# Grouped attention with scores from three float32r products, values held per head, and key tiles in six steps

### Which function is being tuned?

```python
q = (hidden_states @ Wq).reshape(B, S, N_HEADS, HEAD_DIM)
k = (encoder_hidden_states @ Wk).reshape(B, S_enc, N_KV_HEADS, HEAD_DIM)
v = (encoder_hidden_states @ Wv).reshape(B, S_enc, N_KV_HEADS, HEAD_DIM)
q = rms_norm(q, q_norm_w)
k = rms_norm(k, k_norm_w)
k = jnp.repeat(k, groups, axis=2)
v = jnp.repeat(v, groups, axis=2)
scores = jnp.einsum('bqhd,bkhd->bhqk', q, k) * scale
probs = jax.nn.softmax(scores, axis=-1)
out = jnp.einsum('bhqk,bkhd->bqhd', probs, v)
out = out.reshape(B, S, N_HEADS * HEAD_DIM)
return out @ Wo
```

### What was edited?

The keys of one key head and the queries are held as a high part (rounded to float32r) and a low part (the rest), and the scores are the sum of three products of these: high with high, high with low, low with high. The high part of the keys is copied by ScalarE and the low part subtracted by GpSimd, one key head at a time, in two slots; both parts of the queries are made by GpSimd, a batch at a time. The values come in per key head in two slots, where whole batches were held before. The twelve key tiles of the next batch are made two at a time in the first six steps of a batch. The tests on constant arguments and the unchanged lines are cut here.

```diff
-    TILES = [2, 2, 1, 2, 2, 2, 1, 0]
+    TILES = [2, 2, 2, 2, 2, 2, 0, 0]
...
-        val = sb(nc, ctx, "gx_val", [128, 2, NKT, XKV * XD])
-        qT = sb(nc, ctx, "gx_qT", [128, 2, XH, SEQ])
+        khalf = sb(nc, ctx, "gx_khalf", [128, 2, 2, CTX], F32R)
+        val = sb(nc, ctx, "gx_val", [128, 2, NKT, XD])
+        qraw = sb(nc, ctx, "gx_qraw", [128, XH, SEQ])
+        qhalf = sb(nc, ctx, "gx_qhalf", [128, 2, 2, XH, SEQ], F32R)
...
                 tasks.append(("norm", e, 0, None, None))
+                if h == HP - 1 and not (last and j == 1):
+                    tasks.append(("halve_keys", e, 0, None, so_far()))
+                if h == HP // 2 + 1 and not (last and j == 1):
+                    tasks.append(("halve_queries", e, 0, None, None))
...
                 for tile in tiles:
                     tasks.append(("sum_keys", e, tile, None, None))
+                if h % 2 == 0 and h < HP - 2:
+                    tasks.append(("halve_keys", e, h // 2 + 1, None, None))
...
-                sp.dma_start(val[:, slot], k.values_hbm[batch]).then_inc(s.val_in[slot], 16)
+                sp.dma_start(val[:, group % 2], k.values_hbm[batch][:, :, group * XD:(group + 1) * XD])\
+                    .then_inc(s.val_in[group % 2], 16)
...
+                    if h % 2 == 0:
+                        pe.wait_ge(s.k_low, HP * i + e // 2 + 1)
                     pe.wait_ge(s.exped, step)
                     for b in range(NKS):
-                        last = nc.tensor.matmul(ps_s[0:PT, b, 0:KS], qT[:, j, 2 * h:2 * h + 2, :],
-                                                kT[:, j, h // 2, b * KS:(b + 1) * KS], start=True, stop=True)
+                        for x, (of_q, of_k) in enumerate(SPLIT_TERMS):
+                            last = nc.tensor.matmul(ps_s[0:PT, b, 0:KS], qhalf[:, j, of_q, 2 * h:2 * h + 2, :],
+                                                    khalf[:, h // 2 % 2, of_k, b * KS:(b + 1) * KS],
+                                                    start=(x == 0), stop=(x == len(SPLIT_TERMS) - 1))
...
+            def high_keys(slot, count, group, step, copies):
...
+                nc.scalar.copy(khalf[:, group % 2, 0], kT[:, slot, group]).then_inc(s.k_high, 1)
...
+            def low_keys(slot, count, group):
+                pool.wait_ge(s.k_high, count + 1)
+                nc.gpsimd.tensor_tensor(khalf[:, group % 2, 1], kT[:, slot, group], khalf[:, group % 2, 0],
+                                        ALU.subtract).then_inc(s.k_low, 1)
+
+            def halve_queries(batch, slot, used):
...
+                nc.gpsimd.tensor_tensor(qhalf[:, slot, 0], qraw[:], k.ones[:, 0:1].unsqueeze(2)
+                                        .broadcast_to([128, XH, SEQ]), ALU.mult).then_inc(s.q_high, 1)
+                pool.wait_ge(s.q_high, batch + 1)
+                nc.gpsimd.tensor_tensor(qhalf[:, slot, 1], qraw[:], qhalf[:, slot, 0], ALU.subtract)\
+                    .then_inc(s.q_split, 1)
```

More of the change, by code:

```diff
@@ L1829, in grouped_softmax @@
         s = sems(nc, ctx, "gx", "scored negmax exped rtotal probn pv stored projected added "
-                 "k_ps k_sq k_ssq k_mean k_rms k_normed wo_in", pairs="q_in val_in")
+                 "k_ps k_sq k_ssq k_mean k_rms k_normed wo_in q_in q_high q_split k_high k_low", pairs="val_in")
         turned = [sem(nc, ctx, f"gx_turned{j}") for j in range(2)]
@@ L1863, in plan @@
                 copies = so_far()
-                tasks.append(("scores", e, 0, None, copies))
+                tasks.append(("scores", e, 0, None, None))
                 if old:
@@ L1915, in pairs, with slab @@
             run(PAIRS, ending(), [x + NKT // 2 for x in LACKING])
+        def slab(i, e, group):
+            following = group == 0
+            return (e // HP + following) % 2, 2 * XKV * i + XKV * (e // HP + following) + group
         def dve_copies(r):
@@ L1930, in load, with load_values, load_queries @@
                 sp.dma_start(k.raw[:], t["x_ctxT"][n]).then_inc(pre.raw_in, 16)
[L1932 to L1937, removed]
+            def load_values(batch, group, used):
                 if used is not None:
                     sp.wait_ge(s.pv, used)
-                sp.dma_start(val[:, slot], k.values_hbm[batch]).then_inc(s.val_in[slot], 16)
+                sp.dma_start(val[:, group % 2], k.values_hbm[batch][:, :, group * XD:(group + 1) * XD])\
+                    .then_inc(s.val_in[group % 2], 16)
+            def load_queries(i, j, split):
+                if split is not None:
+                    sp.wait_ge(s.q_split, split)
+                sp.dma_start(qraw[:], k.scratch_q[i, :, j]).then_inc(s.q_in, 16)
             load(2)
-            load_q(0, 0, None)
+            load_queries(0, 0, None)
             load_values(0, 0, None)
@@ L1947, in _ @@
                 load(n)
+            load_queries(0, 1, 1)
             def pair(i, first, last):
[L1951 to L1958, removed]
+                for j in range(2):
+                    for g in range(1, XKV + 1):
+                        batch, group = i * 2 + j + g // XKV, g % XKV
+                        if last and j == 1 and group == 0:
+                            continue
+                        load_values(batch, group, None if first and j == 0 and g == 1 else HP * i + XKV * j + g - 1)
+                        q = (j + 1) * PIECES + g + 1
+                        if g < XKV and not (last and (j == 1 or g > 1)):
+                            load(2 * PIECES * i + q)
+                        if g == 2 and not last:
+                            load_queries(i + 1, j, 2 * i + j + 2)
             pair(0, True, False)
@@ L1992, in task @@
                     if h == 0:
-                        pe.wait_ge(s.q_in[j], 16 * i + 16)
-                        for b in range(2):
-                            pe.wait_ge(copied[b], use[b])
+                        pe.wait_ge(s.q_split, 2 * i + j + 1)
+                    if h % 2 == 0:
+                        pe.wait_ge(s.k_low, HP * i + e // 2 + 1)
                     pe.wait_ge(s.exped, step)
                     for b in range(NKS):
-                        last = nc.tensor.matmul(ps_s[0:PT, b, 0:KS], qT[:, j, 2 * h:2 * h + 2, :],
-                                                kT[:, j, h // 2, b * KS:(b + 1) * KS], start=True, stop=True)
+                        for x, (of_q, of_k) in enumerate(SPLIT_TERMS):
+                            last = nc.tensor.matmul(ps_s[0:PT, b, 0:KS], qhalf[:, j, of_q, 2 * h:2 * h + 2, :],
+                                                    khalf[:, h // 2 % 2, of_k, b * KS:(b + 1) * KS],
+                                                    start=(x == 0), stop=(x == len(SPLIT_TERMS) - 1))
                     last.then_inc(s.scored, 1)
@@ L2022, in task @@
                             pe.wait_ge(s.added, i)
-                        if h == 0:
-                            pe.wait_ge(s.val_in[j], 16 * i + 16)
+                        pe.wait_ge(s.val_in[h // 2 % 2], 64 * i + 32 * (e // HP) + h // 4 * 16 + 16)
                     pe.wait_ge(copied[bank], use[bank] - 1 if early else use[bank])
@@ L2027, in task @@
                     for x in range(0, PV) if early else range(PV, NKT):
-                        last = nc.tensor.matmul(ps_o[:, 0, 0:2 * PT], val[0:KT, j, x, h // 2 * 128:(h // 2 + 1) * 128],
+                        last = nc.tensor.matmul(ps_o[:, 0, 0:2 * PT], val[0:KT, h // 2 % 2, x, :],
                                                 pT[:, x], start=(x == 0), stop=(x == NKT - 1))
@@ L2074, in task @@
                     square(key_tile(i, e, n)[1], n)
+                elif kind == "halve_keys":
+                    high_keys(*slab(i, e, n), n, step, use)
                 elif kind == "turn_keys":
@@ L2084, in task @@
                                    ps_o[:, 0, 0:2 * PT].rearrange("d (h n) -> d h n", h=4)).then_inc(s.stored, 1)
+            def high_keys(slot, count, group, step, copies):
+                if copies is not None:
+                    for b in range(2):
+                        act.wait_ge(copied[b], copies[b])
+                if step is not None and not (isinstance(step, int) and step < 2):
+                    act.wait_ge(s.scored, step - (group == 0))
+                nc.scalar.copy(khalf[:, group % 2, 0], kT[:, slot, group]).then_inc(s.k_high, 1)
             for tile in range(NKT):
@@ L2089, in _ @@
                     copy_keys(act, nc.scalar.copy, 0, tile - 1, 0, (tile - 1) // 2)
+            high_keys(0, 0, 0, None, (NKT // 2, NKT // 2))
             pairs(act, task)
@@ L2101, in task @@
                     root(key_tile(i, e, n)[1], n)
+                elif kind == "halve_keys":
+                    low_keys(*slab(i, e, n), n)
+                elif kind == "halve_queries":
+                    j = e // HP
+                    halve_queries(2 * i + j + 1, 1 - j, HP * (2 * i + j))
                 elif kind == "split":
@@ L2107, in split @@
                 split_piece(nc, k, pool, pre, n, slot)
```

(9 more changed lines are left out.)

### What did one profiled run look like?

How to read it: one execution, slowest core, us unless ns; L and a number is a source line. 1 busy time by engine, 2 the same in 40 slices (tenths; PEclk the granted TensorE clock), 3 DMA queues, 4 the chain that set the end, 5 groups by cost and what they waited for, 6 DMA issues and landing times. The chain is left out here.

```text
span 3597.6 us, 45709 instructions
## 1 busy us (share of the span) xinstructions
PE 3160.0 (88%) x15160; PEld 2262.5 (63%) x15160; DVE 2068.1 (57%) x3047; ACT 1187.6 (33%) x2054; POOL 987.6 (27%) x839
## 2 busy tenths in 40 slices
PE   6889988989888887969977668999999999999868
PEld 4438546753864484569953336777777777777655
DVE  6755766677566652255558445655656565565451
ACT  3322323323232221122212234444444444444320
POOL 2304221431333040044206243232333233232010
PEclk8999999989999998979988889999999999999969
DMA  1260053015202506711025231221111122111000
GB/s 39 60 163 4 23 128 96 20 36 144 51 25 65 159 1 275 292 66 40 35 72 161 95 130 68 68 85 63 57 61 64 63 82 73 57 57 52 1 37 11
DMA packets 162427, 276.75 MB, mean 77 GB/s; under 512 B 82065, under 2 KB 110177, under 8 KB 156113
## 3 DMA queue, kind: packets, MB, share of 16 engines
q1 hardware_dynamic: 108496, 199.08, 17.1%
q10 hardware_dynamic: 53760, 75.52, 6.4%
HBM read 208.63 MB, written 65.93 MB: 76 GB/s over the span
## 5 line engine op out<-in xcount | busy, mean ns | idle before, releaser
L2096 POOL TENSOR_TENSOR gx_krms_sb<-gx_kmean_sb,minus_half_sb 125x4 f32<-125x4 f32 x192 | 193.5, 1008 | 835.2 <-DVE gx_kmean_sb L2121 835.2
L1998 PE MATMUL gx_ps_s<-gx_kT_sb,gx_qT_sb 128*112 128x500 f32 x768 | 346.6, 587 | 18.4 <-ACT gx_kT_sb L2049 14.8
L2028 PE MATMUL gx_ps_o<-gx_pT_sb,gx_val_sb 125*128 125x224 f32 x1536 | 316.1, 356 | 0.0
L2135 DVE TENSOR_REDUCE gx_negmax_sb<-gx_ps_s 112x1 f32<-112x1500 f32 x128 | 220.2, 1720 | 161.0 <-PE gx_ps_s L1998 161.0
L1976 PE MATMUL gx_ps_k<-ga_wk_sb,ga_piece_sb 128*125 128x512 f32 x1152 | 302.5, 409 | 6.6 <-PEq L1684 6.6
L2119 DVE TENSOR_REDUCE gx_kssq_sb<-gx_ksq_sb 125x4 f32<-125x512 f32 x192 | 131.6, 685 | 271.5 <-ACT gx_ksq_sb L2063 271.5
L2028 PEld LDWEIGHTS gx_ps_o<-gx_pT_sb,gx_val_sb 125*128 125x128 f32 x1536 | 281.1, 190 | 0.1
L472 PE MATMUL gv_psv<-gv_wv_sb,gv_vraw_sb 128*128 128x512 f32 x576 | 261.8, 602 | 12.1 <-ACT gv_vstage_sb L480 12.1
L381 DVE SCALAR_TENSOR_TENSOR gp_conv_sb<-gp_raw_sb,gp_w_sb,gp_conv_sb 128x896 f32<-128x896 f32 x192 | 241.4, 1262 | 37.5 <-ACT gp_conv_sb L369 33.0
L2013 PEld LDWEIGHTS gx_ps_t<-ident_sb,gx_prob_sb 112*125 112x125 f32 x1536 | 203.8, 189 | 85.6 <-issue 60.1
L303 PE MATMUL gp_proj<-xnT_sb,gp_w_sb 128*128 128x448 f32 x512 | 222.5, 581 | 34.2 <-DMA gp_w_sb<-gdn_w 27.3
(11 more groups left out here) (288 smaller groups left out, 5712.5 us busy)
## 6 DMA issues: line engine op xcount, KB each, us to landing
gx_val_sb<-values_hbm SPq DMA_DIRECT2D x16, 3072.0 KB, 9.9
values_hbm<-gv_vstage_sb ACTq DMA_DIRECT2D x144, 256.0 KB, 2.1
ca_kv_sb<-c_ctx SPq DMA_DIRECT2D x16, 1536.0 KB, 10.6
ca_kvT_sb<-c_ctxT SPq DMA_DIRECT2D x16, 1500.0 KB, 14.3
ga_raw_sb<-x_ctxT SPq DMA_DIRECT2D x48, 500.0 KB, 3.5
gv_vraw_sb<-c_ctxT ACTq DMA_DIRECT2D x72, 256.0 KB, 3.2
rs_raw_sb<-s_w SPq DMA_DIRECT2D x8, 1536.0 KB, 6.4
values_hbm<-fm_vstage_sb ACTq DMA_DIRECT2D x36, 256.0 KB, 2.6
```

The lines of the kernel that those rows point to most:

```text
L1998: last = nc.tensor.matmul(ps_s[0:PT, b, 0:KS], qT[:, j, 2 * h:2 * h + 2, :], kT[:, j, h // 2, b * KS:(b + 1) * KS], start=True, stop=True)
L2028: last = nc.tensor.matmul(ps_o[:, 0, 0:2 * PT], val[0:KT, j, x, h // 2 * 128:(h // 2 + 1) * 128], pT[:, x], start=(x == 0), stop=(x == NKT ...
L2096: nc.gpsimd.tensor_tensor(krms[:, tile % 2], kmean[:, tile % 2], k.minus_half[0:KT, 0:4], ALU.pow)\
L2135: nc.vector.tensor_reduce(negmax[:, e % 2:e % 2 + 1], ps_s[0:PT, :, 0:KS], AX.XY, ALU.max, negate=True).then_inc(s.negmax, 1)
```

### How long did it take before?

| what | value |
|---|---|
| time, median of 3 runs | 3608.41 us (3605.41 to 3608.73) |
| the profiled execution's own time | 3599.56 us |
| its span | 3597.6 us, mean granted TensorE clock 0.939 |
| busy over the span | TensorE 88%, VectorE 57%, ScalarE 33%, GpSimd 27% |
| busy from 2600 to 2700 us, inside this stage | TensorE 97.29 us, VectorE 57.94, ScalarE 44.09, GpSimd 31.64; clock 1.00 |
| scores, all of L1998 | 346.6 us busy in 768 matmul records |
| GpSimd's roots, L2096 | 193.5 us busy in 192, 1008 ns each |

### What did the forecast say?

TensorE was taken to set the pace, busy nearly all of each step. The terms summed as 131 + 66 - 34 + 8 = 171 us slower, giving 3,780 us, range 3,700 to 3,850.

### What happened to the run time?

Change in run time: +7.2%.

The changed kernel takes 3866.06 us (median of 4 runs, 3864.97 to 3870.63), the kernel before 3606.91 us beside it. The ratio is 1.0724, with a 95% interval of 1.0711 to 1.0737: 259 us slower, where 171 were forecast, and above the top of the range.

The account below looks back on a forecast made before the run.

Parts of the forecast that it names:

- The scores' saving: Each step's scores: nine float32r products about 2.1 us for 2.67, some 0.5 us a step, 64 us over 128 steps.
- The odd steps: Head pairs 0, 2, 4: subtraction ahead of roots moves second key transpose 2.9 us later in 45 steps, 131 us slower.
- The batch ends: Batch's end: output copy, key copy and subtraction precede next scores, 5.3 us instead of 0.9; fifteen times 4.4 is 66 us.
- the other steps: Remaining steps: 0.5 us given back four times in fifteen batches and some 4 us in the last, 34 us together.
- splitting the first queries and keys: First queries and keys: splitting them costs about 8 us.
- The strongest way to the other side: GpSimd queue: quick subtraction clears the roots' way; about 3,595 us, or 3,545 if batch ends hide too; chance of faster 0.10.

### Why was the prediction right about the waits and wrong about the work behind them?

The main cause of the measured 259 us is order in in-order queues, not the arithmetic: the waits that this order makes, and TensorE's lower clock behind them. GpSimd's subtraction for the keys' low part stands ahead of the two roots that TensorE's key transposes need in every odd step that makes keys, and at each batch's end copy and subtraction follow one another on the path to the next scores. With the subtraction put behind the roots alone the kernel took 3670.2 us instead of 3866.1, that is 196 us less. With the batch-end copy listed earlier as well it took 3658.0 us, and with the pieces of context also asked for ahead of values and queries 3595.0 us, 0.25% faster than the kernel before. The same products, copies, subtractions, transfers and spread of key tiles over the steps are in that kernel.

- **The scores' saving, forecast at 0.5 us a step: right.** From the first score product to the first transposes behind it, it was 2.51 us before (2607.15 to 2609.66) and is 2.05 after (2793.47 to 2795.52), both at the full clock. Nine float32r products replace six float32 records and are shorter by 0.46 us. The row of the kernel before that ends this stretch:

```profile
2609.66 1.02 PE L2013 MATMUL gx_ps_t<-ident_sb,gx_prob_sb 112*125 112x112 f32 x8
```

- **The odd steps, forecast at 2.9 us later in 45 steps: right in place and cause, a little high.** The second key transposes came 8.8 us after the step's scores, against 9.2 forecast and 6.3 before: 2.5 us. As a wait it is 138 us more idle time ahead of the key transposes in all, as the 0.46 us that the scores save in these steps is waited away too.
- **The batch ends, forecast at 4.4 us fifteen times: right.** Scores start 5.2 us after the exponential, where it was 0.9: 4.3 us.
- **What failed is the sum, 131 us for the odd steps, 66 for the batch ends, 34 given back by the other steps and 8 for splitting the first queries and keys: it counted the waits and took TensorE's work behind them at its old pace.** It has no term for the clock. From 2802 to 2806 us, behind an odd step's wait, the granted clock is 0.50, the 1.2 GHz level, and the twelve key products that start there take 5.31 us; at the full clock they take 3.03. In 40 of the 45 odd steps they take 4.1 to 5.5 us, and over the run they are busy for 55.7 us more than before, though nothing in them was edited. When useless transposes kept TensorE busy in the odd steps' wait, that excess went (301.9 us busy) and the kernel took 3811.4 us, 55 us less, with more work. The scores behind a batch end take 3.8 to 4.1 us instead of 2.2: at 1.6 to 1.9 us that is an estimated 24 to 28 us in fifteen batches. Together these are about 81 us, and the measured time lies 88 above the forecast. Smaller parts go both ways: the key transposes' own work is 10.6 us longer, the first scores come 11 us later within the stage than before (58.1 us after its first key product, 47.1 before) where 8 were forecast, and the odd steps' delay is some 17 us below its term. The Trainium skill describes such a case ("TensorE: Matmul & The Clock Gate", section "HAM oscillation — how this bites in real kernels"): a kernel that waits ahead of every tile starts each one at the lower clock. This case's trace agrees in 40 of the 45 odd steps; here the waits come from a queue on GpSimd and not from DMA.
- **The strongest way to the other side, that the subtraction is quick enough to clear the roots' way, at 3,595 us with the batch ends still costing or 3,545 with these hidden, did not happen in the kernel as changed:** a subtraction of 1,500 columns takes 3.37 us, near the 3.45 forecast, and the roots behind it come late. The 3,595 does not come out of the forecast's own terms either: if the 45 odd steps give back 0.5 us each, some 22 in all, 66 - 34 - 22 + 8 is 18 us over the kernel before, about 3,626. With the roots put first and the batch ends left as they were the kernel took 3670.2 us, with the scores behind the batch ends still at 3.6 to 4.1 us. With all three edits, where the batch ends are nearly hidden too, it took 3595.0 us against 3,545; that this is the other figure is chance. The third edit the forecast had not seen: the split of the next piece stands in the same GpSimd queue and waits for a transfer that SyncE's queue holds back behind values and queries (110.8 us of waits with the first two edits, 11.1 once the pieces are asked for first).

What stays open: with all three edits the saving should be larger. Some 26 us of it went into TensorE time without a releaser at the five returns of the loop, and the first scores come 13 us later within the stage than before, as the first queries and keys are split ahead of them. No run here isolates the first of these. The order of the transfers was changed only together with both moves, where it was worth 63 us; its price alone was not measured.

### What carries over to other kernels?

Before work is put on an engine that has time to spare, write down what stands behind it in that engine's queue and who waits for that: GpSimd was busy for 27% of the span, and one subtraction of 3.4 us ahead of two roots of 1 us, in 45 steps, cost 196 us. A wait that is put into the stream of the bounding engine can cost more than its length: here 138 us of waits ahead of the key transposes brought 55.7 us of slower key products behind them. So price the work behind a wait at the lower clock too. When a move frees less than expected, look for the next wait in the same queue, here a transfer asked for too late, before the theory is dropped.

### What did the runs show of the hardware that was not expected?

More work made the kernel faster: 768 useless transpose records, 87 us more of TensorE's busy time in that group (303.9 for 216.6), took 55 us off. In an odd step of that kernel the granted clock stays at its upper level (1.00) where it is 0.50 without them, and the key products' excess of 55.7 us is gone.

The clock does not fall behind every odd step's wait. In the changed kernel TensorE waits some 2.3 us for the first key tile, does 0.65 us of transposes and waits another 0.7 to 1.0 us in nearly every odd step; in 40 of the 45 the twelve key products behind that take 4.1 to 5.5 us, and in five, behind waits of the same length, 3.0 us (those at 2773.22 us, with the clock at 1.00).

With all three edits, at the returns of the loop, TensorE stood still in the middle of its scores for 2.3 to 4.0 us, with 2.0 to 2.5 us ahead of them, once nothing else made it wait there. Of the other kernels only the one with the copy alone listed earlier shows such a row, 0.64 us at one return. The trace has transfers of a kind called instruction, 16 KB each, and the page of the kernel before counts them so:

```profile
q8 instruction: 93, 1.52, 0.2%
```

The page of the kernel with all three edits:

```profile
q8 instruction: 138, 2.26, 0.3%
```

From 2460 to 3260 us, within the loop, the kernel before has none of them, and the kernel with all three edits has 46. Each of its ten pauses at the returns ended 1.4 to 1.9 us after one of these transfers had ended. The Trainium skill says of taken branches that they break the sequential prefetch of instructions and can force a fetch before execution goes on ("Runtime: NRT & Kernel Launch", section "Instruction fetch mechanics"). These transfers and their places agree with it; that the pauses are waits for instructions is likely by this, and no run here isolates it.
